# Sums of weight blocks by casting loads and accumulating transfers, with some reordering at the seams, in a two-layer macaron network on eight cores

**Trace summary.** How to read it: one execution, slowest core, us unless ns; L and a number is a source line. 1 busy time by engine, 2 the same in 40 slices (tenths; PEclk the granted TensorE clock), 3 DMA queues, 4 the chain that set the end, 5 groups by cost and what they waited for, 6 DMA issues and landing times.

```text
span 2507.2 us, 37382 instructions; the slowest of 8 cores (2500.2 to 2507.2 us)
## 1 busy us (share of the span) xinstructions
PE 2445.9 (98%) x12140; PEld 1115.0 (44%) x12140; DVE 1732.7 (69%) x2541; ACT 829.5 (33%) x1431; POOL 263.0 (10%) x210
## 2 busy tenths in 40 slices
PE   6999999989999999999999999999999999999998
PEld 3444444444444444444444444444544444444443
DVE  5777776667776787777877777672344446677776
ACT  4323333544443233334523333351121121233332
POOL 0002121000000012220001212100000000011212
PEclk9999999999999999999999999999999999999999
DMA  9233235753346222213423212470011372312213
GB/s 212 43 51 46 31 51 72 119 92 64 62 63 104 34 43 51 43 34 68 82 38 58 45 32 51 76 122 5 18 34 26 51 125 39 64 34 44 51 26 135
DMA packets 208458, 153.01 MB, mean 61 GB/s; under 512 B 175504, under 2 KB 175632, under 8 KB 208272
## 3 DMA queue, kind: packets, MB, share of 16 engines
q0 software_dynamic: 30128, 90.19, 22.2%
q1 hardware_dynamic: 178144, 60.45, 12.2%
HBM read 189.41 MB, written 8.39 MB: 79 GB/s over the span
## 4 chain that ended last, share of the span: by engine, by line
PE 86%; DVE 5%; issue 3%; DMA 2%; ACT 2%; SPq 0%; DVEq 0%; POOLq 0%; ACTq 0%; POOL 0%
PE P L406 39%; PE P L470 12%; PE P L524 9%; PE P L636 5%; PE P L822 4%; PE P L810 4%; PE P L787 2%; PE P L537 2%; PE P L651 2%; PE P L365 2%; PE P L374 2%; PE P L766 1%; DVE SS L1354 1%; DMA U<-gu_h 1%; DMA R<-x 1%
## 5 line engine op out<-in xcount | busy, mean ns | idle before, releaser
L406 PE MATMUL P<-XT,U 128*128 128x512 bf16 x2784 | 646.8, 379 | 0.9 <-DVE XT L1162 0.9
L406 PE MATMUL P<-U 128*128 128x512 bf16 x2088 | 495.8, 380 | 5.9 <-DVE U L1347 5.1
L406 PEld LDWEIGHTS P<-XT,U 128*128 128x128 bf16 x2784 | 272.5, 98 | 330.1 <-issue 2.2
L470 PE MATMUL P<-U 128*128 128x512 bf16 x1680 | 374.2, 379 | 10.2 <-DVE R L1389 5.2
L406 PEld LDWEIGHTS P<-U 128*128 128x128 bf16 x2088 | 199.9, 98 | 259.4 <-issue 35.4
L905 ACT ACTIVATE P<-P 128x512 f32<-128x512 f32 x254 | 147.8, 582 | 438.8 <-PE P L406 246.0
L470 PEld LDWEIGHTS P<-U 128*128 128x128 bf16 x1680 | 161.7, 98 | 216.3 <-issue 30.7
L1354 DVE TENSOR_TENSOR SS<-P,SS 128x1024 f32<-128x1024 f32 x174 | 212.5, 1223 | 57.7 <-PE P L406 57.5
L524 PE MATMUL P<-U 128*128 128x512 bf16 x1152 | 251.7, 379 | 0.0
L1780 POOL TENSOR_TENSOR R<-SS,R 128x1024 f32<-128x1024 f32 x80 | 188.0, 2350 | 360.9 <-DVE SS L1376 360.9
L1766 POOL DMA_DIRECT2D U<-gu_h x96 | 51.5, 539 | 1550.4 <-PE P L406 810.3
(11 more groups left out here) (109 smaller groups left out, 2320.2 us busy)
## 6 DMA issues: line engine op xcount, KB each, us to landing
U<-gu_h POOLq DMA_DIRECT2D x96, 512.0 KB, 7.1
U<-dn_h POOLq DMA_DIRECT2D x16, 1536.0 KB, 12.8
R<-x SPq DMA_DIRECT2D x16, 512.0 KB, 10.9
y<-R SPq DMA_DIRECT2D x14, 512.0 KB, 3.6
U<-wk_h POOLq DMA_DIRECT2D x2, 1024.0 KB, 10.8
U<-wq_h POOLq DMA_DIRECT2D x2, 1024.0 KB, 11.1
U<-wv_h POOLq DMA_DIRECT2D x1, 2048.0 KB, 23.5
U<-wo_h POOLq DMA_DIRECT2D x1, 2048.0 KB, 17.8
```

The lines of the kernel that those rows point to most:

```text
L406: m = e.matmul(out, u(w0 + dc * 128, 128), mov(dc), start=start and dc == 0, stop=stop and dc == 3, skip_group_check=True)
L470: m = e.matmul(out, u(sta(p), 128), u(mov(p), 512), start=start and p == 0, stop=p == 2, skip_group_check=True)
```

**Old kernel.**

- time, median of 3: 2510.13 us (2508.94 to 2511.95)
- the profiled execution: 2509.01 us, span of the slowest core 2507.2 us
- TensorE (PE) busy: 2445.9 us, 98% of the span
- VectorE (DVE) busy: 1732.7 us, 69%
- ScalarE (ACT) busy: 829.5 us, 33%
- GpSimd (POOL) busy: 263.0 us, 10%
- DMA: 153.01 MB; queue q0 (issued by GpSimd) 90.19 MB, 22.2% of 16 engines' span
- granted TensorE clock: 0.996 to 0.998 on the eight cores

**Task.**

```python
# x: [8, 2048, 1024] f32; integer weights w_gate, w_up [3072, 1024], w_down [1024, 3072]
def ffn(x, w_gate, w_up, w_down):            # weights are scaled by 1/127
    h = silu(x @ wg.T) * (x @ wu.T)
    return h @ wd.T

x = x + 0.5 * ffn0(layernorm(x))
x = x + linear_attention(layernorm(x))       # causal, 16 heads, softplus features, output weight Wo
x = x + 0.5 * ffn0(layernorm(x))
x = x + 0.5 * ffn1(layernorm(x))
x = x + softmax_attention(layernorm(x))      # one head of 1024, scores / 32
x = x + 0.5 * ffn1(layernorm(x))
```

**Patch.** From group 1 on, in each feed-forward block, the three sums of a pair of chunks are no longer made by VectorE. GpSimd issues, right behind the two loads of the chunks, three more loads that bring one addend of each sum from HBM into AS[p] (`pool_sums`), and later three transfers from SBUF to SBUF that add the other addend (`pool_sums2`). The second step of a pair is placed behind a wait for its three loads and both chunks, in GpSimd's one order of instructions: for pair 1 at once, for pair 0 behind the second down pair of the first half (or at once, in group 0 of three blocks), for pair 2 behind the second down pair of the second half. VectorE keeps the two differences, spread over other slots. Four more things change: at the start VectorE normalizes each tile right behind its statistics, and the first weight load waits for the first tile; seven eighths of Wo are loaded earlier; in the first turn of the linear attention some steps change places; and in the softmax attention the last products with the values are split and put into other PSUM banks.

```diff
--- before.py
+++ after.py
@@ -86,6 +86,7 @@
 
         "p_m2", "p_m5", "p_m1", "p_c4", "p_c", "p_ms", "a_s2", "a_c5", "v_w2", "a_sc", "v_hc",
         "v_gs", "v_us", "a_ss", "v_hs", "v_as", "v_bs0", "v_bs1", "v_ha", "v_ws", "v_rc", "o_w2", "v_rf",
+        "as_l0", "as_l1", "as_l2", "as_a0", "as_a1", "as_a2",
 
         "p_q", "a_ex", "v_mn", "a_ln", "v_sp", "p_v", "a_v", "d_kt", "d_qt", "d_ot",
         "p_a", "v_mask",
@@ -316,6 +317,15 @@
         if n >= 3:
             lane_done(e, *LANES[r][n - 3])
 
+    def weights_done(f, g, p):
+
+        return 33 * f + (5 * (p + 1) if g == 0 else 2 * (3 * g + p) + 11)
+
+    def sums_done(e, f, g, p):
+
+        if g:
+            e.wait_ge(S[f"as_a{p}"], 48 * (3 * f + g))
+
     def chunk(h):
         return GU[h // 2] + (h % 2) * 2048
 
@@ -446,7 +456,8 @@
             for i in range(8 * q, 8 * q + 8):
                 x_there(e, 16 * FLN[f] + i)
             e.wait_ge(S[("v_bs0", "v_bs1")[q]], 5 * f + 5)
-        e.wait_ge(S["v_as"], 5 * (12 * f + 3 * g + p + 1))
+        e.wait_ge(S["v_as"], weights_done(f, g, p))
+        sums_done(e, f, g, p)
         m2(0)
         m5(0)
         if left is not None:
@@ -645,7 +656,7 @@
         def wo(kind, t):
             half = int(kind[1])
             step_freed(e, kind, t)
-            e.wait_ge(S["w_o"], 16)
+            e.wait_ge(S["w_o"], 32)
             e.wait_ge(S["d_ot"], 16 * (t + 1))
             for ec in range(8):
                 m = e.matmul(bank(step_bank(kind, t)), u(OT + (t % 2) * 1024 + ec * 128, 128),
@@ -713,16 +724,22 @@
             scores(t, 1)
             proj("q0", t + 1)
             state(t, 0)
-            proj("q1", t + 1)
+            if t:
+                proj("q1", t + 1)
             heads(t, 1)
             scores(t, 2)
             if t:
                 wo("o0", t - 1)
+            else:
+                proj("q1", t + 1)
             state(t, 1)
             if t:
                 wo("o1", t - 1)
+            else:
+                proj("v0", t + 1)
             heads(t, 2)
-            proj("v0", t + 1)
+            if t:
+                proj("v0", t + 1)
             state(t, 2)
             proj("v1", t + 1)
 
@@ -752,6 +769,10 @@
 
     RB = len(LANES[1])
 
+    def pv_bank(i, half):
+
+        return (P6, P7)[half][:, 0:512] if i in (13, 15) else P2[:, half * 512:half * 512 + 512]
+
     def pe_l1(e):
         e.wait_ge(S["w_kt"], 32)
         e.wait_ge(S["w_qt"], 16)
@@ -803,14 +824,18 @@
                              SMB[:, 16 + dc:17 + dc], start=dc == 0, stop=dc == 7)
         m.then_inc(S["p_r"], 1)
 
-        def pv(i):
-            e.wait_ge(S["d_pt"], 16 * (i + 1))
-            for sc in range(16):
+        def pv(i, a=0, b=16):
+            if a == 0:
+                if i >= 1:
+                    e.wait_ge(S["v_r1"], i - 1 if i > 13 else i)
+                e.wait_ge(S["d_pt"], 16 * (i + 1))
+            for sc in range(a, b):
                 for half in range(2):
-                    m = e.matmul(P2[:, half * 512:half * 512 + 512], u(PTB[i % 2] + sc * 128, 128),
+                    m = e.matmul(pv_bank(i, half), u(PTB[i % 2] + sc * 128, 128),
                                  u(VT + sc * 1024 + half * 512, 512),
                                  start=sc == 0, stop=sc == 15)
-            m.then_inc(S["p_pv"], 1)
+            if b == 16:
+                m.then_inc(S["p_pv"], 1)
 
         for i in range(NTL):
             j, c = i // 4, i % 4
@@ -823,9 +848,11 @@
                                  XT[:, ec * T + b * 512:ec * T + b * 512 + 512],
                                  start=ec == 0, stop=ec == 7)
                 m.then_inc(S["p_s"], 1)
-            if i and c < 3:
-                if i >= 2:
-                    e.wait_ge(S["v_r1"], i - 1)
+            if i == 14:
+                pv(13, 0, 10)
+            elif i == 15:
+                pv(13, 10, 16)
+            elif i and c < 3:
                 pv(i - 1)
             if i == 0:
                 e.wait_ge(S["v_rt"], 1)
@@ -835,12 +862,10 @@
                 qproj(j + 1, 2 * c, bank(6))
                 qproj(j + 1, 2 * c + 1, bank(7))
             if c == 3:
-                e.wait_ge(S["v_r1"], i - 1)
                 pv(i - 1)
         e.wait_ge(S["a_p"], 64)
         pe_gate(e, RUNS[2][0])
         pe_up(e, RUNS[2][0])
-        e.wait_ge(S["v_r1"], 15)
         pv(15)
 
     def tensor_prog(e):
@@ -1075,7 +1100,9 @@
                 e.activation(u(PP + b * 512, 512), bank(b), AF.Exp, bias=sm(C_BI + i % 2),
                              scale=INV_SQRT_D,
                              accum_out=sm(C_SU + (i % 2) * 4 + b)).then_inc(S["a_p"], 1)
-            if i:
+            if i == 15:
+                act_rs(e, 93)
+            if i and i != 14:
                 act_rs(e, 80 + i - 1)
         act_silu(e, RUNS[2][0])
 
@@ -1193,7 +1220,10 @@
         if j == 3:
             if g == 0 and f != 2:
                 e.wait_ge(S["p_u"], max(chunk_used(f, h) for h in (2 * p, 2 * p + 1)))
-            e.wait_ge(S["v_as"], 5 * (12 * f + n) + 3)
+            if g:
+                sums_done(e, f, g, p)
+            else:
+                e.wait_ge(S["v_as"], weights_done(f, g, p) - 2)
         o, a, b, op = ((out(1), c1, c1 + 512, ALU.add), (out(2), c0, c0 + 512, ALU.add),
                        (out(0), c0, c1 + 512, ALU.add),
                        (part(c0 + 512), c0 + 512, c1 + 512, ALU.subtract),
@@ -1256,11 +1286,13 @@
             dve_before_third(e, p, slot)
         elif g == 0 and f != 2:
             dve_beside_first(e, f, p, slot)
+        elif g < 3 and q == 1 and p == 2:
+            pass
         elif q == 0 and p == 0:
-            for k, j in (((), ((1, 2), (1, 3)), ((1, 4),), ((2, 0), (2, 1)))[slot]):
-                dve_w(e, f, g, k, j)
+            for j in ((), (), (3,), (4,))[slot]:
+                dve_w(e, f, g, 1, j)
         elif q == 0 and p == 1:
-            for j in ((), (2, 3), (4,), ())[slot]:
+            for j in ((), (3,), (4,), ())[slot]:
                 dve_w(e, f, g, 2, j)
         elif q == 0:
             if seven(f, g, 0):
@@ -1274,11 +1306,8 @@
                 dve_wd(e, f, g, 4)
         elif p == 1:
             if g < 3:
-                for j in ((), (0, 1), (2,), (3,))[slot]:
+                for j in ((), (), (3,), (4,))[slot]:
                     dve_w(e, f, g + 1, 0, j)
-        elif g < 3:
-            for k, j in ((), ((0, 4),), (), ((1, 0), (1, 1)))[slot]:
-                dve_w(e, f, g + 1, k, j)
         elif f == 3 and slot == 3:
             for j in range(3):
                 dve_h(e, f, g, q, p, j)
@@ -1289,20 +1318,17 @@
             for k, j in (((1, 4),), ((2, 0), (2, 1)), ((2, 2),), ((2, 3),))[slot]:
                 dve_w(e, f, 0, k, j)
         elif f == 1 and p == 1:
-            for k, j in ((), ((0, 4), (1, 0)), ((1, 1),), ())[slot]:
-                dve_w(e, f, k, 2 - 2 * k, j)
+            if slot == 1:
+                dve_w(e, f, 0, 2, 4)
         elif p == 0:
             for k, j in (((1, 0),), ((1, 1), (1, 2), (1, 3)), ((1, 4),), ((2, 0),))[slot]:
                 dve_w(e, f, 0, k, j)
         elif p == 1:
-            if slot < 2:
-                for j in ((1,), (2, 3, 4))[slot]:
-                    dve_w(e, f, 0, 2, j)
-            else:
-                dve_w(e, f, 1, 0, slot - 2)
+            for j in ((1,), (2, 3, 4), (), ())[slot]:
+                dve_w(e, f, 0, 2, j)
         else:
-            for k, j in (((0, 2),), ((0, 3), (0, 4)), (), ((1, 0), (1, 1)))[slot]:
-                dve_w(e, f, 1, k, j)
+            for j in ((), (), (3, 4), ())[slot]:
+                dve_w(e, f, 1, 0, j)
             if f == 0 and slot in (1, 2):
                 dve_x(e, 0, 0, 2 + slot)
 
@@ -1424,11 +1450,12 @@
     def dve_beside_unit(e, f, un):
 
         if f == 0:
+            if un == 2:
+                dve_apply(e, 6)
             if un <= 2:
                 e.wait_ge(SX[5 + un], 16)
                 dve_stats(e, 5 + un)
             if un == 2:
-                dve_apply(e, 6)
                 dve_apply(e, 7)
             if 3 <= un <= 6 or 8 <= un <= 11:
                 i = un + (5 if un < 7 else 4)
@@ -1489,9 +1516,7 @@
             for i in range(4):
                 e.wait_ge(SX[i], 16)
                 dve_stats(e, i)
-                if i:
-                    dve_apply(e, i - 1)
-            dve_apply(e, 3)
+                dve_apply(e, i)
             for i in range(4, 6):
                 e.wait_ge(SX[i], 16)
                 dve_stats(e, i)
@@ -1630,13 +1655,22 @@
             fin("k1", t + 1)
             sadd(t, 0)
             mn("q0", t + 1)
-            fin("q0", t + 1)
-            den(t, 1)
-            mn("q1", t + 1)
-            mask(t, 2)
-            rec(t, 1)
-            norm(t, 1)
-            fin("q1", t + 1)
+            if t:
+                fin("q0", t + 1)
+                den(t, 1)
+                mn("q1", t + 1)
+                mask(t, 2)
+                rec(t, 1)
+                norm(t, 1)
```

(67 more changed lines are left out.)

**After the run.** Run time went up by 3.3%.

The changed kernel takes 2596.89 us (median of 5), and the ratio to the kernel before is 1.0328, 95% interval 1.0313 to 1.0343: 3.3% slower, far outside the range of the prediction. The profiled execution took 2587.52 us, its slowest core 2586.0 us, 78.8 us more than the 2507.2 us of before.

The account below looks back on a forecast made before the run. The prediction took TensorE, busy for 98% of the span, to bound the kernel, so only waits could be given back. Its sum was 2510 - 7 (gains) + 6 (losses at 8 places) = 2509 us, range 2496 to 2528.

Parts of the forecast that it names:

- the price of one such place: GpSimd's third addition comes 2 to 5 us late; 0 to 2 us lost at each of 8 places, some 6 us.
- the worst case: Loads land at 16 us or later, each of the 8 places loses 3 us: 2527 us; slower had chance 0.36.
- The loads were to land: On GpSimd for pair 0: chunk and sum loads land in about 12.5 us, up to 16 us if shorter pieces cost more.
- The issue of three transfers: On GpSimd before the third addition: three further issues take about 1.6 us, at 0.54 us each.
- TensorE's slack: Where VectorE waits for the third addition before the fourth pair, TensorE has some 2 to 4 us of slack.
- If the loads landed in time: Case for the 8 places with pair 0's loads on time: about 2502 us.
- The 7 us of gains: Waits given back inside the down pairs and by reorderings at the seams, together about 7 us.
- a freer VectorE: Inside the down pairs, less VectorE work returns say 2 us of 5.2 us of TensorE's waits.
- the reordering at the start and in the two attentions: Seams: 1 us at the start, 2 to 3 us in the linear attention, 2.1 us before the last feed-forward block.
- the split value products: Softmax attention: a split product covers the 2.1 us of waits before the last feed-forward block.
- the reordered first turn: Linear attention: 2 to 3 us gained of the 2.8 us of waits for masks and their neighbours.
- VectorE's work: 108 of VectorE's 240 combinations are taken away, about 74 us of an engine at 69%.

**Why the prediction was wrong.**

The prediction was 2509 us, range 2496 to 2528, with slower at 0.36. The kernel takes 3.3% longer than before (ratio 1.0328; 78.8 us in the profiled executions). The losses below are read by laying two traces side by side: the start of the same ScalarE instruction in one, less its start in the other.

**The main cause is what was put between two additions in GpSimd's one order of instructions.** At eight places GpSimd, between its second and third addition for the down pairs, waited for five loads and then issued three accumulating transfers; VectorE waits for the third addition before it goes on, and TensorE for VectorE. These places hold 42.1 of the 78.8 us. With the accumulating transfers and their wait moved behind the fourth addition, and otherwise the same kernel, they hold 0.1 us and the ratio falls from 1.0328 to 1.0144. A kernel without any such transfers, in which GpSimd is merely held up at the same places so that the third addition is 6.7 us late, loses 63.8 us there, with the same pattern on TensorE. So the traffic by itself is not the cause at these places.

**The step that failed: the price of one such place.** The prediction named this very position, and gave it 0 to 2 us at each place, 6 us in all, and 24 us as the worst case. It was 2.9 to 8.1 us at each. Its terms:

- The loads were to land 12.5 to 16 us after the first issue, and that nearly held: GpSimd went on 12.3 to 15.1 us after it. The wait for them was small: against the time at which the third addition was due it cost 0.0 to 0.8 us at six places, 2.6 and 2.8 us at two, 7.5 us in all.
- The issue of three transfers was to take 1.6 us, by the 0.54 us of a plain load. The third addition started 2.26 us behind the first issue, and it took 3.8 instead of 2.35 us, which the prediction did not count. That is 3.7 us for each place and 30 us in all, four times what the loads cost. With the loads the third addition ended 3.8 to 6.6 us late, not 2 to 5.
- TensorE's slack was put at 2 to 4 us, without a row for it. It is 1.0 us by the eight places (37.4 us of lateness, 29.1 us of stalls) and 1.1 us where GpSimd was held up (6.7 us late, 5.6 us of stall). The trace before showed that VectorE has none towards GpSimd: its line that ends a pair already waited for GpSimd's addition 32 times, 45.0 us in all.
- The clock was left out. After the longest stall, 5.5 us, the granted clock was 0.50, that is 1.2 GHz, and six matmuls took 2.72 instead of 1.46 us; the loss was 8.1 us for a stall of 5.5 us. Over the eight places the losses exceed the stalls by 13.0 us.

If the loads landed in time, the prediction expected about 2502 us (its terms give 2510 - 7 = 2503). At three of the eight places they were there within 0.1 us of the due time, and each of these places still lost 2.9 to 4.7 us.

**A cause that the prediction did not name: the new sums come too late for VectorE.** Its text looked only at who waits for GpSimd, not at who waits for the transfers. A sum is now ready after loads, a wait, issues and 5.0 us of transfer. From group 0 to group 1, in three blocks, no down pairs lie between the quads, and VectorE sat still in front of its differences, up to 6 us (two rows of VectorE in the changed kernel: start us, us, operation, idle before):

```profile
133.10 1.29 DVE L1231 TENSOR_TENSOR U<-U 128x1024 bf16<-128x1024 bf16 x2 [2.02 <-DMA U<-U]
...
153.63 0.69 DVE L1231 TENSOR_TENSOR U<-U 128x1024 bf16<-128x1024 bf16 x1 [5.75 <-DMA U<-U]
```

These places hold 21.3 us. With the transfers issued behind the fourth addition and group 1's sums made by VectorE again, they hold 0.0 us, and the ratio is 1.0056 instead of 1.0144. Moving VectorE's differences later instead gave nothing (ratio 1.0126): TensorE then waited for them itself. The remaining 16.5 us lie mostly at the first two quads of later groups, behind shorter waits of the same kind; 9.5 us stay when only the transfers' place is changed. How much of these is lateness and how much another effect of the traffic was not tried apart.

**The 7 us of gains did not come.** Of these, 2 us were to be given back inside the down pairs by a freer VectorE: with the transfers behind the fourth addition TensorE waits 7.1 us there for VectorE, where it was 5.2 us before. The other 5 us were for the reordering at the start and in the two attentions. With these changes alone the kernel is slower by a ratio of 1.0047. Over the softmax attention, with the split value products, the traces show gains of 1.1 to 5.6 us where 2.1 us were forecast: right in direction. The start gave between -1.4 and +1.8 us, where 1 us of gain was forecast. The early load of Wo was not costed at all: it takes 1792 KB while the first tiles of the linear attention are being transposed. Three transposing transfers that span 14.8 us before span 24.4 us with it and 11.6 us with Wo loaded late, a wait of TensorE of 9.0 us appears with it and goes without it, and that place loses 7.6 us by it. The Trainium skill, "DMA: Bandwidth & Descriptors", section "Issuing engines are not separate DMA queues", says that transfers issued by different engines end up on the same 16 DMA engines and interleave there; these traces agree, since GpSimd's load of 1792 KB lengthens SyncE's transposes. The 2 to 3 us forecast for the reordered first turn were aimed at a wait of 2.8 us for masks. It fell to 0.3 us, but a wait of 2.2 us for another line of VectorE came up in the same attention (L711 after; 0.0 us before), and both are so in the kernel with these changes alone. What the reordering gives in all was not measured by itself.

**What held:** VectorE's work fell by 64 us, where 74 us were forecast, and TensorE gained next to nothing from it. The place that the prediction gave for its slower side, 2527 us, was the right one, but its reason, loads that land at 16 us or later, was not: none did. Some 60 us lie between that and the profiled 2588 us: 18 us more at the eight places (42.1 instead of 24), 38 us elsewhere (21.3 + 16.5), mostly late sums, and some 6 us because the gains were 1 us instead of 7.

**What to carry to other kernels.**

Before a wait goes into an engine's order of instructions, look at what stands behind it and who waits for that: with a consumer that already waits for this engine, nearly every microsecond of the new wait arrives at the bottleneck, and the slack has to be read from the timeline, not guessed. Count the issues as well as the wait: here the loads were nearly on time, and the issuing engine's own time was the larger part. Work that is moved from a half idle engine to transfers becomes a chain of load, wait, issue and transfer (here over 20 us instead of 0.7 us of VectorE), so find for each consumer whether the chain is done in time, above all at the places where stages follow each other without filler. When a change has several parts that use the same DMA engines, cost each one in the stage in which it runs.

**What the runs showed of the hardware.**

- An accumulating transfer costs GpSimd more than a plain load: three issues span 3.7 us against 2.1 us for three loads of the same size. In the changed kernel the 18 of GpSimd's 80 additions that start while such issues are under way take 3.5 to 3.8 us, and the other 62 about 2.35 us.
- A VectorE addition of two bf16 tiles in SBUF, 128x1024, normally 0.68 us, took 4.17 us where it ran beside GpSimd's addition and the issue of transfers, and 1.9 to 3.2 us at the other such places. The Trainium skill, "SBUF — State Buffer", section "SBUF: two separate sides", says that a VectorE operation with two SBUF inputs and a GpSimd operation that reads SBUF exclude each other on a shared pair of ports; the 4.17 us beside a GpSimd addition of 3.82 us agree with that: the one ended at 395.4 us, 0.6 us behind the other.
- A stall of TensorE of 5.5 us costs about 2.6 us more behind it (step of 8.1 us), at a granted clock of 0.50. Behind the stalls of 2.7 to 3.5 us the extra loss was 0.2 us at two places and about 1.9 us at four.
